# A four-layer recurrent model on eight cores: the first layer's setup and sweeps rearranged, with the skip term written into PSUM by ScalarE

## The chip, the cores and the metric

The kernel runs on the 8 cores of one Trainium2 chip. Each core computes one block of 512 tokens by itself; the weights are the same on all. The metric is the device time of the slowest core, in microseconds (us), as the median of several executions. Less is better.

## What is computed

The reference runs four layers, each a sequence mixer and a feed-forward part. The change touches only layer 0, and in its setup the preparation of a butterfly for layer 3. Layer 0's mixer is a recurrence over time with the gated output fed back:

```python
def step(carry, inp):
    state, y_prev = carry
    xBC_t, dt_t, z_t = inp
    xBC = silu(xBC_t + y_prev @ W_rxbc.T)
    dtr = silu(dt_t + y_prev @ W_rdt.T)
    ...
    dt = jax.nn.softplus(dtr + dt_bias)
    dA = jnp.exp(dt * A)
    state = state * dA[:, :, None, None] + dt[:, :, None, None] * x_h[:, :, :, None] * B_hn[:, :, None, :]
    y = (state * C_hn[:, :, None, :]).sum(-1) + D_param[None, :, None] * x_h     # the skip term
    g = y.reshape(B, D_SSM) * silu(z_t)
    ms = jnp.mean(gg * gg, axis=-1, keepdims=True)
    yn = (gg * jax.lax.rsqrt(ms + EPS)).reshape(B, D_SSM) * norm_w
```

Beside it stands a mixture of 8 experts (128 to 512 to 128, one expert picked per token), whose sum gates the mixer's output. Layer 3 uses a butterfly of nine stages on its up and down weights; seven of them stay within blocks of 128 and are folded into the weights during layer 0's setup, by matmuls.

## The kernel before

Because each step feeds on the last one's output, the kernel iterates instead: it computes all 512 steps as a chunked scan (four chunks of 128) with the previous guess of `y` fed back, seven times over. These are the sweeps. Sweeps 0 and 1 are in bf16 ("low"), sweeps 2 to 6 in fp32; sweep 0 has nothing to feed back. Sweeps 2 and 3 use three bf16 parts of the feed-back weights (`w_r`), 4 to 6 two.

Each engine has its own program, in the order of the code; engines meet at semaphores. `need(engine, name, k, i)` waits for the i-th signal of that name in sweep k. Setup (`setup_stage`) and the sweeps (`recurrence`) are stages with a barrier behind each.

**A sweep on TensorE** (`sweep`, lines 663 to 796): `feed_back(0)` (16 matmuls of 256 columns with two parts), the small dt matmuls (line 699), `feed_back(1)`; two small sums of `lda` into bank 4 (lines 707, 708); `log_decays(c)` for four chunks (line 716) into banks 0 and 1; transposes of B into bank 4 (`bT`), B times C (line 729), transposes of x; `chunk_state` (745), `e` (758), then for each half q `own_chunks(q)` (769) and `past_chunks(q)` (778), then `mean_square(q)` (785).

**The fill.** The experts' matmuls are 68 units (36 up, 32 down), of two 512-column fp32 passes each. They are dealt out over places of a sweep by a table written by hand, `FILL`: "head" behind `feed_back(1)`, "cross" behind the last `log_decays`, "own" between the two halves, "tail" behind `past_chunks(1)` and ahead of the first mean square, "after" between the two mean squares. Behind finished up-units ScalarE takes a Relu (`hidden`, line 862), at the same place in its own order.

**A sweep on VectorE:** from the dt matmul a chain of small instructions to `lda`; four pre-activations (line 983); the copy of the small sums (991), for which the transposes into bank 4 wait; `Gm` (996), `dtx` and `dtxe` (1005, 1006); the state chain of `S` and `GM` (1011 to 1023); then for each half the skip (`with_skip`, line 1029, two instructions that add D times x to the PSUM result), `past_added` (1036, 1039) and the gate (1044); at the end the normalization into `Yb` (1055, 1059).

**ScalarE** has the exponentials and logarithms, two table loads a sweep (881, 887), four Silus (886), four decays (895), `bT` (893), `E` (899), Square (914), Ln and Exp of the norm (917, 919). **POOL** has `lda_upto` (834), `lda_rep` (836), the experts' inputs `xe` (815) and the last two parts of `w_r` (844, 849), which it makes in sweep 0 with one copy from ScalarE (904).

**Setup.** The butterfly runs as 14 groups of four blocks, up and down sides by turns: `make_mats` scales a swap matrix (ScalarE for the up side, line 234; POOL for the down side, line 236), `mix` multiplies (TensorE, 247) into one of three banks by turns, `move` adds (VectorE, 255). A block waits for the move three blocks before it. Between the groups stand the input norm, the routing of the experts (affinities, rank, picks), the projections, the taps of the convolution (449), and two rows of layer 3's position bias (332, 391).

## Time and profile before

| | us |
|---|---|
| median of 3 executions | 514.39 |
| lowest and highest | 512.69, 542.93 |
| the profiled execution | 513.35 |
| its span (slowest core, 4) | 511.4 |
| busy: TensorE, VectorE, ScalarE, POOL | 427.9, 345.2, 295.1, 188.7 |

A page of the profile gives each engine's busy time, the costliest groups of instructions with what they waited for, and the table in slices. Views of the trace give single stretches: a timeline lists instructions in order of time, with the engine's idle time ahead of one in brackets and what ended it. PE is TensorE, DVE is VectorE, ACT is ScalarE. The ends of matmuls are modelled, so a group can seem to overlap the next by some 0.15 us; starts are the better guide.

### The profile page before, as it was taken

The numbers are of one execution on the slowest core, as the hardware profiler recorded it, in microseconds if no ns is written. First come the engines' busy times: TensorE is split into PE (matmuls) and PEld (weight loads), VectorE is DVE, ScalarE is ACT, GpSimd is POOL, SyncE is SP. The second block draws the span as 40 slices with busy tenths as digits, with TensorE's granted clock in tenths as the row PEclk, the third lists the DMA queues.
The fourth block names the chain that finished last, engine by engine and source line by source line (L and its number), as shares of the span: only waits on it lengthen the run. The fifth ranks groups of instructions, "written<-read, shape, count | busy, mean of one in ns | idle before, by whom it ended". The sixth has DMA issues, their size and how long they took to land. (4 is left out here: it accounts for less than half of the span.)

```text
span 511.4 us, 8611 instructions; the slowest of 8 cores (505.2 to 511.4 us)
## 1 busy us (share of the span) xinstructions
PE 427.9 (84%) x2874; PEld 266.6 (52%) x2874; DVE 345.2 (68%) x920; ACT 295.1 (58%) x681; POOL 188.7 (37%) x211
## 2 busy tenths in 40 slices
PE   3768757879999898998965687799999968899994
PEld 2545633436666566665732345444666343577772
DVE  3594659585656778696965645467888144999994
ACT  4251873545526262626344255648999265899993
POOL 3213188212106061423306600170850013899950
PEclk9586857999999999999966879898999988999997
DMA  7942000830000000000003673166310003600000
GB/s 196 269 154 106 5 1 1 275 110 0 1 1 0 3 0 1 0 2 1 1 0 67 223 196 139 38 156 136 66 24 2 1 10 97 140 1 4 1 3 21
DMA packets 15025, 31.39 MB, mean 61 GB/s; under 512 B 4884, under 2 KB 9316, under 8 KB 14180
## 3 DMA queue, kind: packets, MB, share of 16 engines
q1 hardware_dynamic: 14980, 30.82, 21.8%
q8 instruction: 25, 0.41, 0.4%
q14 instruction: 20, 0.16, 0.1%
HBM read 28.84 MB, written 1.97 MB: 60 GB/s over the span
## 5 line engine op out<-in xcount | busy, mean ns | idle before, releaser
L1655 ACT ACTIVATE l_sc<-l_sc,l_nmax 128x512 f32<-128x512 f32 (+3 forms) x128 | 81.0, 636 | 6.2 <-DVE l_nmax L1720 5.9
L1720 DVE CUSTOM_DVE_ANT_0 l_sc<-bank,l_gb 128x512 f32<-128x512 f32 (+3 forms) x128 | 71.8, 585 | 7.4 <-PE bank L1597 6.7
L1604 PE MATMUL bank<-ident,l_sc 128*128 128x128 f32 x416 | 69.9, 282 | 5.1 <-ACT l_sc L1655 3.9
L1604 PEld LDWEIGHTS bank<-ident,l_sc 128*128 128x128 f32 x416 | 48.6, 142 | 25.9 <-ACT l_sc L1655 22.0
L1688 POOL TENSOR_TENSOR l_gb<-l_position_bias,l_gate 128x512 f32<-128x512 f32 x56 | 58.0, 1061 | 7.9 <-DVE l_nmax L1720 7.8
L834 POOL TENSOR_TENSOR l_lda_upto<-l_upto,l_lda 128x512 f32<-128x512 f32 x20 | 20.2, 1040 | 102.5 <-DVE l_lda L979 102.5
L1597 PE MATMUL bank<-k_stack,q_stack 96*128 96x512 bf16 (+3 forms) x128 | 43.2, 348 | 0.3 <-DMA k_stack<-l_parts_dram_k 0.3
L1584 DVE COPY l_PT<-bank 128x512 f32<-128x512 f32 (+3 forms) x64 | 37.7, 588 | 3.5 <-PE bank L1604 3.0
L653 PE MATMUL bank<-l_xe,l_position_bias 128*128 128x512 f32 x64 | 33.4, 655 | 0.0
L1582 ACT ACTIVATE l_PT<-bank 128x512 f32<-128x512 f32 (+3 forms) x64 | 32.0, 500 | 0.0
L1614 PE MATMUL bank<-l_PT,l_vm 128*32 128x128 f32 x832 | 29.6, 278 | 1.8 <-DVE l_PT L1584 1.8
L1498 POOL MEMSET l_vm<- 128x2048 f32 x2 | 3.6, 1809 | 71.8 <-POOLq L43 71.8
L661 PE MATMUL bank<-l_position_bias 128*128 128x512 f32 x64 | 30.1, 593 | 0.0
L236 POOL TENSOR_TENSOR l_GM<-l_act,l_coef 128x128 f32<-128x128 f32 x28 | 12.0, 449 | 38.3 <-PE bank L247 30.3
L914 ACT ACTIVATE l_t<-l_g 128x512 f32<-128x512 f32 (+1 forms) x14 | 8.7, 622 | 29.3 <-DVE l_g L1044 29.3
L688 PE MATMUL bank<-l_Yb,l_w_r 128*128 128x256 bf16 x208 | 24.7, 273 | 0.0
L1655 ACT ACTIVATION_READ_ACCUMULATOR l_sc<-l_sc,l_nmax 128x1 f32 x128 | 24.7, 193 | 0.0
L1614 PEld LDWEIGHTS bank<-l_PT,l_vm 128*32 128x32 f32 x832 | 20.9, 110 | 7.2 <-ACT l_PT L1582 4.0
L1023 DVE TENSOR_TENSOR l_GM<-l_decay,l_Gm 128x512 f32<-128x512 f32 (+1 forms) x28 | 23.5, 838 | 0.0
L1677 POOL TENSOR_TENSOR l_gb<-w_rel,w_slope 128x512 f32<-128x512 f32 x16 | 16.2, 1040 | 15.4 <-DVE l_nmax L1720 15.3
L688 PEld LDWEIGHTS bank<-l_Yb,l_w_r 128*128 128x128 bf16 x208 | 19.6, 98 | 3.1 <-DVE l_Yb L1059 0.8
L247 PE MATMUL bank<-l_g,l_GM 128*128 128x129 f32 x56 | 11.7, 354 | 9.3 <-ACT l_GM L234 3.8
(389 smaller groups left out, 959.3 us busy)
## 6 DMA issues: line engine op xcount, KB each, us to landing
l_position_bias<-l_bias_rows_dram SPq DMA_DIRECT2D x16, 448.0 KB, 6.6
l_position_bias<-in_w SPq DMA_DIRECT2D x2, 2048.0 KB
l_xe<-moe_pick SPq DMA_DIRECT2D x1, 2048.0 KB, 8.9
l_position_bias<-moe_coef SPq DMA_DIRECT2D x1, 2048.0 KB, 9.7
l_share<-l_share_dram SPq DMA_DIRECT2D x4, 512.0 KB, 6.2
q_stack<-l_parts_dram_q SPq DMA_DIRECT2D x2, 864.0 KB
k_stack<-l_parts_dram_k SPq DMA_DIRECT2D x6, 288.0 KB
l_parts_dram_q<-l_parts SPq DMA_DIRECT2D x6, 128.0 KB, 1.7
```

Of the source, the lines that this page charges most:

```text
L653: pe.matmul(bank[:, :], w["w1"][:, e, f * P:(f + 1) * P], w["xe"][:, e, :], start=(e == 0), stop=False)
L661: last = pe.matmul(ps[UP_BANKS[e % 2]][:, :], w["w2"][:, e, f, :], w["h"][:, f, :], start=(f == 0), stop=(f == FT - 1))
L688: last = pe.matmul(ps[n][:, HALVES[q]], w_r[:, part, h, p * P:(p + 1) * P], Yb[:, h, HALVES[q]], start=(h == 0 and part == 0), stop=(h == ...
L1023: dve.tensor_tensor(GM[:, c, :, :], decay[:, c, :, :], Gm[:, c, :][:, None, :].to_broadcast([P, NHM, P]), ALU.mult).then_inc(s["GM_done"], 1)
L1582: engine.activation(dst, src, ACT.Copy).then_inc(s["act_copied"], 1)
L1584: engine.tensor_copy(dst, src).then_inc(s[copier(n) + "_copied"], 1)
L1597: pe.matmul(ps[SCORE_BANKS[n % NBUF]][:, 0:k], stacks[0][:, g, c, i * P:(i + 1) * P], stacks[1][:, g, c, 0:k], start=True, stop=True).then ...
L1604: last = pe.transpose(ps[TURN_BANKS[n % NTURN]][:, j * P:(j + 1) * P], sc[:, n % RING_TILES, j * P:(j + 1) * P], mem["ident"][:, :])
L1614: last = pe.matmul(ps[OUT_BANK][cols, i * P:(i + 1) * P], vm[:, g, j, cols], PT[:, m % 2, c, j, :], start=False, stop=(g == GROUPS - 1 and ...
L1655: act.activation(sc[:, n % RING_TILES, 0:k], sc[:, n % RING_TILES, 0:k], ACT.Exp, scale=-1.0, bias=nmax[:, n:n + 1], accum_out=rsum[:, i, ...
L1688: pool.tensor_tensor(t["gb"][:, n % n_gate, :], bias(h, i), gate[:, i, h:h + 1].to_broadcast([P, NT]), ALU.mult).then_inc(s["pool_gated"], 1)
L1720: dve.tensor_tensor_reduce(sc[:, n % RING_TILES, 0:k], mem["ps"][SCORE_BANKS[n % NBUF]][:, 0:k], b, 1.0, 3e38, ALU.add, ALU.min, nmax[:, n ...
```

## The change

It keeps what is computed and changes who does it, where, and in which order.

- Butterfly: a pair of banks for each side, two blocks in a bank. A group waits only for its own side's previous step; `move` waits for pairs. The down side's mats of steps 3 to 6 (groups 7, 9, 11, 13) are made by ScalarE (activation) instead of POOL.
- Setup's order: affinity matmuls behind group 1; squares, picks and project(2) shifted; the mean shares bank 3 with the small results. ScalarE makes the first four `h` inputs and the first part of `w_r` before the picks' coefficients. The split of `w_r` into three parts and the first four products `xe` move from sweep 0 into setup. The load of `w2` is issued behind the picks' transfers.
- Sweeps: the skip is written by ScalarE, D times x, into the banks of the own chunks, and the own-chunk matmuls add onto it (start=False). The first add of the past chunks then reads that bank and covers all 256 columns of each half, with `E` zeroed once for the first chunk. The log-decays go one by one behind B times C and the x transposes. `mean_square(0)` goes ahead of "tail". A new place "fed" stands between `feed_back(0)` and the dt matmuls; "after" is gone; the counts change.

```diff
-BUTTERFLY_BANKS = (5, 6, 7)
+BUTTERFLY_BANKS = ((6, 7), (4, 5))
...
-                pe.wait_ge(s[crossed[side]], FT3 * k + b + 1)
-                if n >= len(BUTTERFLY_BANKS):
-                    pe.wait_ge(s["moved"], n - len(BUTTERFLY_BANKS) + 1)
                 if k:
-                    pe.wait_ge(s["moved"], block_of(k - 1, side, b) + 1)
+                    pe.wait_ge(s["moved"], block_of(k - 1, side, b | 1) + 1)
...
-            make_mats(pool, 5)
-            for g in range(7, GROUPS_OF_BLOCKS, 2):
-                make_mats(pool, g)
+            make_mats(pool, 5, False)
+            pool.wait_ge(s["r_parts"], 1)
+            pool.tensor_tensor(w_raw, w_raw, m["w_r"][:, 0, :, :], ALU.subtract).then_inc(s["r_parts"], 1)
...
+            pool.wait_ge(s["r_parts"], 3)
+            pool.tensor_tensor(m["w_r"][:, 2, :, :], w_raw, m["w_r"][:, 1, :, :], ALU.subtract).then_inc(signal["rest"], 1)
+            pool.wait_ge(signal["pick_spread"], 16)
+            for e in range(FT):
+                pool.wait_ge(signal["t_ready"], e + 1)
+                pool.tensor_tensor(w["xe"][:, e, :], w["xe"][:, e, :], w["h"][:, e, :], ALU.mult).then_inc(signal["xe_done"], 1)
+            pool.wait_ge(s["row_mm"], 2)
+            pool.memset(m["E"][:, :, 0:P], 0.0)
...
-            make_mats(act, 6)
+            make_mats(act, 6, True)
+            make_mats(act, 7, True)
+            act.wait_ge(s["scaled"], 2)
+            for h in range(2):
+                last = act.activation(m["w_r"][:, 0, h, :], w_raw[:, h, :], ACT.Copy)
+            last.then_inc(s["r_parts"], 1)
+            act.wait_ge(s["xh_done"], 1)
+            for e in range(FT):
+                hidden_input(act, w, e).then_inc(signal["t_ready"], 1)
...
             row_moved(0)
-            make_mats(act, 8)
+            make_mats(act, 8, True)
+            make_mats(act, 9, True)
             row_moved(1)
...
+            act.wait_ge(s["r_parts"], 2)
+            act.activation(m["w_r"][:, 1, :, :], w_raw, ACT.Copy).then_inc(s["r_parts"], 1)
+            for g in range(10, GROUPS_OF_BLOCKS):
+                make_mats(act, g, True)
...
-FILL = {0: dict(cross=1, own=4, tail=4, after=3), 1: dict(head=3, cross=2, own=3, tail=4, after=2), 2: dict(head=3, cross=2, own=1, tail=4, after=1),
-        3: dict(head=3, cross=1, own=1, tail=3), 4: dict(head=3, cross=1, own=1, tail=3), 5: dict(head=3, cross=1, own=1, tail=3), 6: dict(head=3, cross=1, tail=3)}
-PLACES = ("head", "cross", "own", "tail", "after")
+FILL = {0: dict(cross=4, own=5, tail=6), 1: dict(fed=1, head=3, cross=3, own=4, tail=3), 2: dict(fed=1, head=3, cross=2, own=3, tail=3),
+        3: dict(fed=1, head=2, cross=1, own=2, tail=2), 4: dict(fed=1, head=2, cross=1, own=1, tail=2), 5: dict(fed=1, head=2, own=1, tail=2),
+        6: dict(head=2, cross=1, own=1, tail=2)}
+PLACES = ("fed", "head", "cross", "own", "tail")
...
                     feed_back(0)
+                    fill(k, "fed")
...
-                log_decays(0)
-                log_decays(1)
-
                 need(pe, "act_done", k, 1)
...
                 last.then_inc(s["g_mm"], 1)
+                log_decays(0)
...
                 last.then_inc(s["xT_mm"], 1)
+                log_decays(1)
                 log_decays(2)
                 log_decays(3)
...
                 def own_chunks(q):
-                    need(pe, "decay_done", k, 3 + q)
+                    need(pe, "skip_done", k, q + 1)
...
-                                             start=True, stop=True, skip_group_check=True)
+                                             start=False, stop=True, skip_group_check=True)
...
+                mean_square(0)
                 fill(k, "tail")
-                mean_square(0)
-                fill(k, "after")
                 mean_square(1)
...
                 for q in range(2):
+                    need(act, "decay_done", k, 3 + q)
+                    for j in range(2):
+                        last = act.activation(own_bank(q, j), av[:, X_T[j], HALVES[q]], ACT.Copy, scale=m["d_skip"][:, j:j + 1])
+                    last.then_inc(s["skip_done"], 1)
+                for q in range(2):
                     need(act, "e_mm", k, q + 1)
...
-                def with_skip(q):
-                    need(dve, "intra_mm", k, q + 1)
-                    for j in range(2):
-                        last = dve.scalar_tensor_tensor(g[:, j, HALVES[q]], av[:, X_T[j], HALVES[q]], m["d_skip"][:, j:j + 1], own_bank(q, j), ALU.mult, ALU.add)
-                    last.then_inc(s["skip_done"], 1)
-
...
-                    dve.tensor_tensor(g[:, :, cols], g[:, :, cols], E[:, :, cols], ALU.add).then_inc(s["t_add"], 1)
+                    dve.tensor_tensor(g[:, :, HALVES[q]], E[:, :, HALVES[q]], ps[q][:, :].rearrange("p (j t) -> p j t", j=2), ALU.add).then_inc(s["t_add"], 1)
```

## Rows read from the trace of the kernel before

**Rows 1.** All cores: the slowest, its span and mean granted clock.

```profile
core 4: 511.4 us, clock 0.904
```

**Rows 2.** Stretches of core 4, sweeps 0 to 6: length, busy by engine, granted clock, DMA.

```profile
core 4: us, PE busy (x) PEld busy (x) DVE busy (x) ACT busy (x) POOL busy (x), PEclk, DMA share, GB/s
63.74:96.19 32.45, 22.54 (x89) 10.62 (x89) 22.22 (x37) 16.66 (x30) 20.92 (x15) 0.74 0.18 66
96.19:121.46 25.27, 21.52 (x125) 11.45 (x126) 17.71 (x42) 12.62 (x25) 4.80 (x5) 1.00 0.40 112
121.46:152.21 30.75, 30.08 (x182) 19.40 (x179) 19.21 (x45) 14.42 (x28) 4.80 (x5) 1.00 0.00 1
152.21:180.47 28.26, 26.02 (x168) 17.75 (x166) 20.30 (x46) 12.35 (x24) 8.12 (x8) 1.00 0.00 1
180.47:207.86 27.39, 25.14 (x158) 16.97 (x158) 20.92 (x47) 12.35 (x24) 9.39 (x9) 1.00 0.00 1
207.86:235.24 27.38, 25.13 (x158) 16.96 (x158) 20.94 (x47) 12.35 (x24) 9.41 (x9) 1.00 0.01 1
235.24:261.06 25.82, 22.55 (x139) 15.21 (x139) 20.27 (x47) 13.12 (x25) 9.41 (x9) 0.97 0.00 1
```

**Rows 3.** Timelines around sweep 6: start, us, engine, line, count, [idle before <-releaser].

```profile
231.64 1.13 PE L785 MATMUL bank<-l_t,ones 128*128 128x256 f32 x4 [1.53 <-ACT l_t L914]
...
235.24 0.36 PE L699 MATMUL bank<-l_w_rdt,l_Yb 128*128 128x8 bf16 x8 [0.72 <-DVE l_Yb L1059]
...
237.20 2.74 PE L661 MATMUL bank<-l_position_bias 128*128 128x512 f32 x6
...
240.14 1.96 PE L716 MATMUL bank<-l_lda_upto,l_after 128*128 128x512 f32 x4
...
240.75 0.18 DVE L991 COPY l_small<-bank 128x32 f32<-128x32 f32 x1
...
248.12 0.38 ACT L899 ACTIVATE l_E<-bank 128x256 f32<-128x256 f32 x1 [1.57 <-PE bank L758]
...
251.67 0.86 DVE L1029 SCALAR_TENSOR_TENSOR l_g<-l_act,l_d_skip,bank 128x256 f32<-128x256 f32 x2
```

**Rows 4.** Timeline of ScalarE, the end of setup.

```profile
42.99 0.59 ACT L420 ACTIVATE l_coefT<-bank 8x512 f32<-8x512 f32 x1 [6.74 <-PE bank L368]
...
52.05 0.59 ACT L391 ACTIVATE l_t<-bank 16x512 f32<-16x512 f32 x1 [5.49 <-PE bank L332]
...
54.75 2.91 ACT L513 ACTIVATE l_position_bias<-ln_xc,l_ln_b,l_ln_g 128x512 f32<-128x512 f32 x4
57.57 1.26 ACT L234 ACTIVATE l_GM<-l_act,l_coef 128x128 f32<-128x128 f32 x4
...
63.74 0.22 ACT L874 ACTIVATE l_dt_abs<-l_dt_raw 128x16 f32<-128x16 f32 x1 [1.21 <-PEq L43]
```

**Rows 5.** Timeline of TensorE in setup: the butterfly groups with idle time before them.

```profile
21.03 0.77 PE L247 MATMUL bank<-l_rs,l_GM 128*128 128x128 f32 x2 [1.19 <-POOL l_GM L236]
...
27.34 0.47 PE L247 MATMUL bank<-l_g,l_GM 128*128 128x129 f32 x2 [1.88 <-ACT l_GM L234]
...
36.31 0.46 PE L247 MATMUL bank<-l_g,l_GM 128*128 128x129 f32 x2 [1.96 <-ACT l_GM L234]
...
40.45 0.46 PE L247 MATMUL bank<-l_rs,l_GM 128*128 128x128 f32 x2 [2.16 <-POOL l_GM L236]
```

**Rows 6.** VectorE timeline beside POOL; lines 1023 and 72: ns min/median/max.

```profile
54.92 0.93 DVE L255 SCALAR_TENSOR_TENSOR l_rs<-l_rs,l_coef,bank 128x128 f32<-128x128 f32 x3
...
L1023 DVE TENSOR_TENSOR l_GM<-l_decay,l_Gm x28: 676/682/1753, 75.0 to 250.7; 128x512 f32<-128x512 f32 x20, 128x512 bf16<-128x512 f32 x8
...
L72 ACT ACTIVATE ln_rs<-ln_rs x8: 416/416/417, 7.6 to 414.0; 128x256 f32<-128x256 f32 x8
```

**Rows 7.** Timelines of TensorE and POOL in sweep 0.

```profile
70.95 4.94 POOL L815 TENSOR_TENSOR l_xe<-l_xe,l_position_bias 128x512 f32<-128x512 f32 x4
...
72.27 2.07 PE L653 MATMUL bank<-l_xe,l_position_bias 128*128 128x512 f32 x2
...
87.48 2.79 PE L653 MATMUL bank<-l_xe,l_position_bias 128*128 128x512 f32 x6
```

More of the change, by code:

```diff
@@ L232, in make_mats @@
                 dst = mats[:, 2 * (k % 2) + side, b, :]
-                if side == UP:
-                    engine.activation(dst, swap[:, st, :], ACT.Copy, scale=scale).then_inc(s["crossed_up"], 1)
+                if by_act:
+                    engine.activation(dst, swap[:, st, :], ACT.Copy, scale=scale).then_inc(s["crossed_up" if side == UP else "crossed_late"], 1)
                 else:
@@ L239, in mix @@
             for n, k, side, b, st in butterfly_blocks(g):
-                pe.wait_ge(s[crossed[side]], FT3 * k + b + 1)
-                if n >= len(BUTTERFLY_BANKS):
-                    pe.wait_ge(s["moved"], n - len(BUTTERFLY_BANKS) + 1)
+                if side == DOWN and k >= ON_GPSIMD:
+                    pe.wait_ge(s["crossed_late"], FT3 * (k - ON_GPSIMD) + b + 1)
+                else:
+                    pe.wait_ge(s["crossed_up" if side == UP else "crossed_down"], FT3 * k + b + 1)
                 if k:
-                    pe.wait_ge(s["moved"], block_of(k - 1, side, b) + 1)
+                    pe.wait_ge(s["moved"], block_of(k - 1, side, b | 1) + 1)
                 elif side == DOWN:
                     pe.wait_ge(s["across"], 2 * FT3)
-                pe.matmul(ps[BUTTERFLY_BANKS[n % 3]][:, 0:width(side)], mats[:, 2 * (k % 2) + side, b, :], (up if side == UP else down)[:, b, 0:width(side)],
+                pe.matmul(mixed_at(side, b), mats[:, 2 * (k % 2) + side, b, :], (up if side == UP else down)[:, b, 0:width(side)],
                           start=True, stop=True).then_inc(s["mixed"], 1)
@@ L253, in move @@
                 new = state if k < INNER - 1 else f["up_inner"] if side == UP else f["w_down"]
[L254 removed]
+                dve.wait_ge(s["mixed"], block_of(k, side, b | 1) + 1)
                 dve.scalar_tensor_tensor(new[:, b, 0:width(side)], state[:, b, 0:width(side)], coef[:, side, OWN, st, b:b + 1],
[L256 removed]
+                                         mixed_at(side, b), ALU.mult, ALU.add).then_inc(s["moved"], 1)
         @block.sync
@@ L275, in _ @@
             sp.dma_start(onehot[:, :], A["bucket_onehot"]).then_inc(s["rows_loaded"], 16)
-            for dst, src in w["loads"][MIX_FIRST:]:
+            for dst, src in w["loads"][MIX_FIRST:-1]:
                 sp.dma_start(dst, src).then_inc(signal["experts_loaded"], 16)
@@ L282, in _ @@
             sp.dma_start(w["xe"][:, :, :], pick_dram.partition_broadcast(P)).then_inc(signal["pick_spread"], 16)
+            for dst, src in w["loads"][-1:]:
+                sp.dma_start(dst, src).then_inc(signal["experts_loaded"], 16)
             sp.wait_ge(signal["ct_done"], 1)
@@ L828, in add_expert @@
                 pool.tensor_tensor(w["gff"][:, :], (w["gff"] if e else w["xn"])[:, :], w["tmp"][e % 2], ALU.add).then_inc(s["summed"], 1)
-            w_raw, w_r = (w["cbc"][:, 0:2, :], sweeps[0]["w_r"]) if w is not None else (None, None)
             for k, m in enumerate(sweeps):
@@ L902, in sweep @@
                         hidden_input(act, w, e).then_inc(routed["t_ready"], 1)
-                    act.wait_ge(s["rest"], 1)
-                    act.activation(sweeps[0]["w_r"][:, 1, :, :], w["cbc"][:, 0:2, :], ACT.Copy).then_inc(s["mid"], 1)
                     for e in range(FT + 2, NE):
-                        act.wait_ge(s["xe_done"], e - 1)
+                        act.wait_ge(routed["xe_done"], e - 1)
                         hidden_input(act, w, e).then_inc(routed["t_ready"], 1)
@@ L914, in sweep @@
                     act.activation(t1[:, :, cols], g[:, :, cols], ACT.Square).then_inc(s["sq_done"], 1)
-                    filled(k, "after" if q else "tail")
                     need(act, "ms_mm", k, q + 1)
```

69 lines of the change are left out of this document (28 added, 41 removed).

## Prediction

> **What bounds the kernel now.** I read the view of all cores first, then the table of the page in 40 slices, then busy time by stretches, then the timelines of each engine at the seams. All cores end together and the slowest, core 4, has a span of 511.4 us; the profiled execution took 513.35 us, so 1.95 us lie around the span [rows 1]. The diff touches only layer 0: its setup, and seven sweeps of the recurrence, which end with the output matmul at 261.06 us. The rest of the span runs the same code before and after and is taken as fixed.
>
> Setup takes 63.74 us and the sweeps 197.32 us [rows 2]. I cut the sweeps where TensorE starts the small dt matmuls (line 699); sweep 0 starts at its first activation. In sweeps 2 to 6 TensorE is busy for 30.08, 26.02, 25.14, 25.13 and 22.55 us of 30.75, 28.26, 27.39, 27.38 and 25.82 us; in sweeps 0 and 1 for 22.54 of 32.45 and 21.52 of 25.27 us [rows 2]. So from sweep 2 on a sweep is TensorE's work plus its gaps. In sweeps 3 to 5 there are just two, each named in its row: 1.53 us ahead of the second mean square (the first one stands behind the "tail" units, so ScalarE gets to the second half's Square late), and 0.72 us ahead of the dt matmuls, waiting for VectorE's `Yb` [rows 3]. VectorE is busy 20.3 to 20.9 us of those sweeps: it isn't the bound, but it sets when the first Square can start.
>
> In setup ScalarE ends last. It waits 6.74 us for the coefficient transposes and 5.49 us for the second bias row, then works without a break to its last table load at 62.5 us; the barrier takes 1.2, and the first activation of sweep 0 starts at 63.74 [rows 4]. What comes late is TensorE, which walks the butterfly in order and stands idle 1.19, 1.88, 1.96 and 2.16 us in four groups [rows 5].
>
> **The setup part.** Now block n of the butterfly waits for the move of block n-3 (three banks), inside its own group. With a bank pair for each side a group of four waits only for the same side's previous step. The four idles (7.19 us) [rows 5] are of this kind, or wait for mats that POOL makes late. Against that, the affinity matmuls now stand behind group 1 and behind `ln_c`; that is one group, 1.6 to 2.1 us at the clock of that stretch, and VectorE's routing chain comes about 1.2 us later, but the two projections come as much earlier. I let 5.5 of the 7.2 us arrive at the second bias row, so that row moves from 52.05 to about 46.5.
>
> Behind it ScalarE has, now, the row (0.5), two weight copies (1.1), four inputs `h` (2.91), two groups of mats (2 x 1.26), two table loads and two Silus (3.6): 10.5 us [rows 4]. After: the row, one 128x1024 copy (1.06), four groups of mats (5.04), loads and Silus: about 10.3 us. The `h` inputs and the first copies go into today's waits of 6.74 and 5.49 us, with the groups 7 and 9 (2.5 us): 6.5 us into 12.2, covered; without that cover they would cost their length. The last six butterfly groups take TensorE 8.7 us now and VectorE ends 9.1 us after they begin, so ScalarE stays last by a hair. Behind the last copy POOL has a subtraction of twice 512 columns (about 2.5 us) and four products, 4.94 us in all [rows 7]: 7.5 us from 47 us on, ends near 55 and is also no bound. SP issues `w2` behind the picks, some 7 us of transfer that nothing needs before the first fill. Setup: -5.5 us, from -2 (half the idles come back as waits for ScalarE's mats, six groups at 1.2 GHz need 12.3 us in place of 8.7) to -7.5.
>
> POOL's new work lies beside VectorE's moves. The trace shows what that does: line 1023, which reads two operands from SBUF, takes 0.68 us alone and up to 1.75 us while POOL works. The moves read one from PSUM; at 54.92 us, beside POOL, three of them still take 0.93 us [rows 6]. The Trainium skill, "GPSIMD Engine Reference", section "Key points", says that POOL shares its SBUF interfaces with VectorE and contends with instructions that have two SBUF inputs. By that rule too the moves go free, and the taps, which do have two, were to lose if they met the added work; they are over by then.
>
> **The sweep part.** (a) VectorE drops four skip instructions a sweep, each pair 0.86 us busy and 0.78 from start to start [rows 3]: 1.6 us. Its first add goes from 0.42 to about 0.69 us, as it now covers 512 columns: net 1.3. ScalarE gains four 128x256 writes into PSUM. No such write is in the trace; the nearest row, 128x256 from SBUF to SBUF, is 0.42 us [rows 6], so 1.6 us, put between its fourth decay and its `E`, for which it now waits 1.57 us [rows 3]. Hidden. It may cost up to 0.9 us each, bound by the 128x512 activations, before `E` is late for the past-chunk matmuls. The Trainium skill, "ScalarE: Activation LUTs", "Step-by-step: what each stage is for", calls PSUM the lower-latency destination for ScalarE; by that rule the writes would be shorter still and the sum the same.
>
> (b) With the mean square ahead of "tail", the 1.53 us gap is covered by two or three units of the fill (0.86 us each: 2.58 for the three ahead of the small sums) [rows 3]. (c) A "fed" unit covers the 0.72 us gap. (d) The new order costs something: `bT` shares bank 4 with the small sums, and so waits for their copy on VectorE, which stands behind four pre-activations and starts at 240.75, 5.51 us behind the dt matmul. Today three head units and two log-decays fill TensorE until the copy is there: its log-decays start at +4.90 and take 1.8 us [rows 3]. With two head units and the log-decays moved behind, TensorE is through at +4.90 - 0.86 = 4.0 to 4.15 and waits until +5.8: a new gap of 1.6 us in sweeps 4 to 6, and 0.75 in sweep 3, whose feed-back has a third part.
>
> (e) Units move. Counted from dt to dt ("fed" belongs to the sweep that it stands in front of), there are now 12, 14, 11, 8, 8, 8 and 7; after 16, 14, 12, 8, 7, 5 and 6.
>
> Sum, in us:
> - sweep 2: 30.08 + 0.86 = 30.95, for 30.75: +0.2
> - sweep 3: 26.02 + 0.75 + 0.1 = 26.9, for 28.26: -1.35
> - sweep 4: 25.14 - 0.86 + 1.6 + 0.1 = 26.0, for 27.39: -1.4
> - sweep 5: 25.13 - 3 x 0.86 + 1.6 + 0.85 (no "fed" unit ahead of sweep 6) = 25.0, for 27.38: -2.35
> - sweep 6: the second mean square starts 22.4 us behind dt in place of 22.95: -0.5
> - sweep 1: a Relu (0.6) now stands ahead of its Silus, on the chain through the table load to the decays that TensorE waits for: +0.6
> - sweep 0: four more units. Three more "cross" units run at 1.2 GHz in part (one took 2.07 us there, three 2.79 at 2.4 GHz) [rows 7] and push the state chain by 3.3 us; its "own" units wait for POOL's experts 4 to 7 (1.24 us each alone) [rows 7], so the tail units start at about 88.4 to 89 where it is 87.48 now. POOL's first four products and both subtractions are gone from this stretch, so VectorE's four products of decays, 1.43 to 1.75 us each there against 0.68 alone, come down and absorb the 3.3. Six tail units follow: +0.5, from -2 to +6.
>
> Sweeps together -4.3 us. Without the skip's removal Square(0) would come 0.5 us too late for the mean square in each late sweep, so the skip's removal is worth 1 to 3 us of this, not the 9 us by which VectorE gets shorter.
>
> 513.35 - 5.5 - 4.3 = 503.5 us. The median of the runs is 1 us above the profiled one; the forecast for the median is 503.5 and I leave that 1 us in the range.
>
> **Rivals.** Sweeps alone: ScalarE gets 5.04 us of mats for POOL, and with late mats setup ends where it does now, within 2 us. Then 513.35 - 1 - 4.3 = 508. For it: ScalarE's tail is as long as before; against: its waits of 12 us. Chance 0.22. Setup alone: the gap behind the small copy and the heavier sweep 0 eat the sweeps' gain: 513.35 - 5.5 = 508, sweep 0 at its upper bound. Chance 0.17. The slower side: TensorE stays at 1.2 GHz in sweeps 0 and 1. The mean granted clock is 0.74 in sweep 0 and 1.00 from then on [rows 2]; 30 units at 2.07 in place of 0.86 us are 36 us, less the gaps of 13.7 us that these sweeps have, +22: 526 us. It decides from eight such units on, where 8 x 1.2 = 9.7 us take back the gain. Against it: the fill gets denser in sweep 0, and today its tail units already run at the upper level [rows 7]. Chance 0.06. Both parts pay: 0.55.
>
> **Numbers.** The likeliest case is 503.5, by itself 498 to 509. The range takes in both single-part cases and the lower bounds: 497 to 511. A change under 2% (10.3 us) is about what a measurement of this kernel can't tell from none, and that bound, 504.1, lies within my likeliest case: faster 0.52 (most of the 0.55 and a little of the others), same 0.42, slower 0.06.
>
> **What would show it.** Setup: the first activation of sweep 0 at 58 us in place of 63.74, TensorE's gaps in the butterfly gone. Sweeps: no gap ahead of the second mean square; one ahead of `bT` of 1.6 us in sweeps 4 to 6; 26.0 us for sweep 4. Wrong if ScalarE's PSUM writes take over 0.9 us, if POOL's products hold sweep 0, or if the granted clock falls in sweeps 1 to 6.

## The result and the profile after

| us | before | after |
|---|---|---|
| median, first comparison | 513.88 | 509.23 |
| ratio with its 95% interval | | 0.9871 [0.9838, 0.9904] |
| the profiled execution | 513.35 | 502.72 |
| its span, slowest core | 511.4 | 500.9 |
| second comparison (`a1_after`): median | 514.3 | 508.62 |
| ratio | | 0.9898 [0.9881, 0.9915] |
| there: span of the median core | 508.0 | 499.4 |
| there: span of the slowest of eight | 512.3 | 506.9 |
| busy: TensorE, VectorE, ScalarE, POOL | in the table ahead | 426.0, 327.9, 311.0, 182.4 |

The kernel is 1.0 to 1.3% faster. (One of the six executions, at 532.81 us, had four cores at a clock near 0.83; such slow executions are left out of every ratio here.) The profiled execution flatters the kernel: its time is 502.72 us, while four others took 507.96 to 509.28. In these most cores still end at 496 to 501 us, but one or two end at 505.9 to 507.5 with a mean clock of 0.91. The rows of the second comparison say the same, as medians over its executions: the median core gained 8.6 us, the slowest of eight only 5.4. So two questions stand: what was gained on an ordinary core, and what makes some cores late. For the second the evidence is indirect, as no core that late was profiled: the slowest are at 500.9 and 504.1 us in the two profiles of the changed kernel.

The stretches of the changed kernel, core 5, cut as [rows 2] are:

```profile
core 5: us, PE busy (x) PEld busy (x) DVE busy (x) ACT busy (x) POOL busy (x), PEclk, DMA share, GB/s
49.87:82.26 32.39, 25.08 (x96) 11.36 (x97) 16.88 (x33) 17.16 (x33) 10.83 (x9) 0.79 0.53 152
82.26:110.34 28.08, 24.53 (x124) 12.46 (x125) 16.31 (x38) 14.62 (x30) 4.80 (x5) 0.88 0.00 1
110.34:141.25 30.91, 30.54 (x183) 20.13 (x182) 17.91 (x41) 15.77 (x31) 4.80 (x5) 1.00 0.01 1
141.25:168.52 27.27, 26.11 (x166) 17.66 (x165) 19.18 (x43) 14.14 (x28) 9.41 (x9) 1.00 0.00 1
168.52:194.94 26.42, 24.66 (x157) 16.59 (x156) 19.16 (x43) 14.15 (x28) 9.40 (x9) 1.00 0.00 1
194.94:222.15 27.21, 24.73 (x152) 17.19 (x152) 18.47 (x42) 13.96 (x28) 8.12 (x8) 0.94 0.01 2
222.15:249.49 27.34, 23.84 (x137) 15.92 (x137) 18.53 (x43) 14.91 (x29) 9.40 (x9) 0.94 0.00 1
```

Read the clock column. Before, it was 1.00 from sweep 1 to 5 and 0.97 in sweep 6. Here it is 0.88 in sweep 1 and 0.94 in sweeps 5 and 6, and these sweeps are the ones that miss the forecast. Setup ends at 49.87 us in place of 61.87 on the same core.

The same sweep 5 on two cores of this execution shows what happens there. TensorE's timeline, core 2:

```profile
199.80 0.38 PE L732 MATMUL bank<-l_lda,ones 128*128 128x16 f32 x2
201.81 0.52 PE L703 MATMUL bank<-ident,l_act 128*128 128x128 f32 x3 [1.64 <-DVE l_small L1008]
202.17 1.06 PE L750 MATMUL bank<-l_act 128*128 128x128 f32 x8
203.06 1.02 PE L740 MATMUL bank<-l_lda_upto,l_after 128*128 128x512 f32 x2
```

and core 5:

```profile
198.76 0.37 PE L732 MATMUL bank<-l_lda,ones 128*128 128x16 f32 x2
200.77 0.81 PE L703 MATMUL bank<-ident,l_act 128*128 128x128 f32 x3 [1.64 <-DVE l_small L1008]
201.37 1.92 PE L750 MATMUL bank<-l_act 128*128 128x128 f32 x8
203.08 1.62 PE L740 MATMUL bank<-l_lda_upto,l_after 128*128 128x512 f32 x2
```

Both wait 1.64 us for the copy of the small sums, the new wait ahead of the B transposes. Behind it core 2 goes on at 2.4 GHz; on core 5 the same eight matmuls take 1.92 in place of 1.06 us, which is the 1.2 GHz level. The mean granted clock of the sweep is 1.00 on core 2 and 0.94 on core 5, its length 25.55 and 27.21 us. I call this a fall of the clock; it costs 1.66 us each time. Over both profiled executions of the changed kernel, 13 of 48 of the sweeps 4 to 6 have one: 3, 3 and 2 in sweeps 6, 5 and 4 of the first execution, 3, 1 and 1 in the second; 11 of them on cores 0, 1 and 5, and not in every sweep of these. The kernel before has none in 24. The Trainium skill, "TensorE: Matmul & The Clock Gate", Part 1, says that the lower level is the default, which activity releases, and that how many matmuls of the same kernel run at it differs from run to run; the two timelines agree with the second part, as even the cores of one execution differ.

Where the time went, as means over the cores (8 of before, 16 of the two profiled executions after), cut as above:

| us | before | after | change | forecast |
|---|---|---|---|---|
| setup | 60.7 | 51.1 | -9.6 | -5.5 |
| sweeps 0 and 1 | 57.45 | 60.56 | +3.1 | +1.1 |
| sweeps 2 to 6 without falls | 139.6 | 135.8 | -3.8 | -5.4 |
| falls in sweeps 4 to 6 (13 x 1.66 / 16) | 0 | 1.4 | +1.4 | 0 |
| sum, at the end of layer 0 | | | -8.9 | -9.8 |

On a mean core the sum came out close by luck: setup gave 4.1 us more than forecast, and the sweeps 5.0 us less. What can make a core late comes on top: sweep 1 is 26.3, 28.1 or 30.4 us long, by core and chance, where it was 25.27 on all eight. And the code behind layer 0, which the forecast took as fixed, isn't equal on all cores: from the output matmul to the end it takes 247.4 to 252.0 us in these two executions (249.2 to 253.4 before). Core 0 of the first has three falls and still ends at 497.8 us, below its median core, as that rest takes it 247.5.

### The profile page after: what moved, and what is told of

Same layout as the page of the kernel before. It is cut to its first block and busy times, and to the rows that moved or that the text cites. A ratio compares the mean times of both kernels' runs of the same rounds, so it can differ in the third digit from the quotient of the medians.

```text
span 500.9 us, 8612 instructions; the slowest of 8 cores (496.5 to 500.9 us)
## 1 busy us (share of the span) xinstructions
PE 426.0 (85%) x2874; PEld 265.0 (53%) x2874; DVE 327.9 (65%) x892; ACT 311.0 (62%) x725; POOL 182.4 (36%) x196
## 5 line engine op out<-in xcount | busy, mean ns | idle before, releaser
L1613 PEld LDWEIGHTS bank<-ident,l_sc 128*128 128x128 f32 x416 | 47.7, 140 | 26.9 <-ACT l_sc L1664 23.5
L1606 PE MATMUL bank<-k_stack,q_stack 96*128 96x512 bf16 (+3 forms) x128 | 42.6, 343 | 1.0 <-DMA k_stack<-l_parts_dram_k 1.0
L676 PE MATMUL bank<-l_xe,l_position_bias 128*128 128x512 f32 x64 | 34.5, 675 | 1.2 <-POOL l_xe L836 1.2
L1591 ACT ACTIVATE l_PT<-bank 128x512 f32<-128x512 f32 (+3 forms) x64 | 32.2, 503 | 0.0
L909 ACT ACTIVATE l_decay<-bank 128x512 f32<-128x512 f32 x28 | 16.3, 597 | 13.2 <-PE bank L740 13.2
L676 PEld LDWEIGHTS bank<-l_xe,l_position_bias 128*128 128x128 f32 x64 | 13.1, 217 | 16.4 <-issue 12.2
L1686 POOL TENSOR_TENSOR l_gb<-w_rel,w_slope 128x512 f32<-128x512 f32 x16 | 16.2, 1040 | 14.3 <-DVE l_nmax L1729 14.2
L1040 DVE TENSOR_TENSOR l_GM<-l_decay,l_Gm 128x512 f32<-128x512 f32 (+1 forms) x28 | 21.0, 750 | 0.0
```

What stands on the lines that cost most here:

```text
L676: pe.matmul(bank[:, :], w["w1"][:, e, f * P:(f + 1) * P], w["xe"][:, e, :], start=(e == 0), stop=False)
L1040: dve.tensor_tensor(GM[:, c, :, :], decay[:, c, :, :], Gm[:, c, :][:, None, :].to_broadcast([P, NHM, P]), ALU.mult).then_inc(s["GM_done"], 1)
L1591: engine.activation(dst, src, ACT.Copy).then_inc(s["act_copied"], 1)
L1606: pe.matmul(ps[SCORE_BANKS[n % NBUF]][:, 0:k], stacks[0][:, g, c, i * P:(i + 1) * P], stacks[1][:, g, c, 0:k], start=True, stop=True).then ...
L1613: last = pe.transpose(ps[TURN_BANKS[n % NTURN]][:, j * P:(j + 1) * P], sc[:, n % RING_TILES, j * P:(j + 1) * P], mem["ident"][:, :])
```

## The experiments

**The changed kernel again** (`a1_after`), timed beside the next three.

> The changed kernel as it is, beside the others on one chip. Its profile spans 500.9 us where four of five other executions took 508 to 509, each with one to three cores of about 507 us at a mean clock near 0.91 beside cores of 497 to 500. Theory A (the new wait of 1.64 us ahead of the B transposes lets TensorE fall to 1.2 GHz in some of the sweeps 1, 4, 5, 6, by chance on each core): again a median of 507 to 510, and in the profile some cores with a sweep of 28.1 us in place of 26.4, their clock low right behind that wait. Theory B (the slow cores lose it in setup or in the later layers): the sweeps are alike on all cores.

508.62 us, 0.9898 [0.9881, 0.9915]. Its slowest core in the profile, 5, has sweep 0 at 33.81, sweep 1 at 30.41 and sweep 6 at 27.36 us; core 4 has 32.04, 26.28 and 25.68, which is 7.6 us less, but a fall in sweep 4 (28.06) that core 5 has not. The two end 4.3 us apart (504.1 and 499.8), as core 5 has the shorter setup by 2.6. So the largest share of such a difference is sweeps 0 and 1 (5.9 us), not the late sweeps.

**The wait taken away** (`e1_decays_ahead`). Two log-decays back ahead of the B transposes, as before:

```diff
+                log_decays(0)
+                log_decays(1)
+
                 need(pe, "act_done", k, 1)
...
                 last.then_inc(s["g_mm"], 1)
-                log_decays(0)
...
                 last.then_inc(s["xT_mm"], 1)
-                log_decays(1)
```

> The changed kernel with two of the four log-decays back ahead of the B transposes. They fill the wait behind the copy of the small sums. Theory A: the wait of 1.64 us is gone in sweeps 4 to 6 (sweep 4 from 26.4 to about 24.9 us), the clock stays at 1.00 from sweep 2 on, all cores alike; median 497 to 501, so 8 to 11 us under the changed kernel. Theory B: only the wait itself goes, 1.5 us in each of three sweeps, 0.8 in one: median 503 to 505, single cores still 7 us longer than the others.

498.93 us, 0.9698 [0.9676, 0.9719]: 9.7 us less than the changed kernel beside it. All eight cores have 30.27, 26.24, 25.34, 24.57 and 24.60 us in sweeps 2 to 6, to 0.05 us, without one fall in 40 sweeps. Against the sweeps without falls (30.91, 27.27, 26.42, 25.55, 25.69) that is 4.8 us from the wait itself, although the log-decays only moved and all other work stayed. The median core's span went from 499.4 to 494.7 us, the slowest of eight from 506.9 to 497.1. So some 5 us more came off the slowest core than the wait itself is worth. The falls, up to three of 1.66 us on a core, are the likely reason; but it is argued, as no core of the changed kernel that ended at 505 us or later was profiled, and the code behind layer 0 varies by nearly as much. Sweep 1 got worse: 27.96 on five cores, 30.4 on three, none at 26.3. The three are those whose sweep 0 took 33.8 us, so how sweep 0 runs counts there too.

**The skip back on VectorE** (`e2_skip_vector`), the rest as changed:

```diff
-                for q in range(2):
-                    need(act, "decay_done", k, 3 + q)
-                    for j in range(2):
-                        last = act.activation(own_bank(q, j), av[:, X_T[j], HALVES[q]], ACT.Copy, scale=m["d_skip"][:, j:j + 1])
-                    last.then_inc(s["skip_done"], 1)
...
+                def with_skip(q):
+                    need(dve, "intra_mm", k, q + 1)
+                    for j in range(2):
+                        last = dve.scalar_tensor_tensor(g[:, j, HALVES[q]], av[:, X_T[j], HALVES[q]], m["d_skip"][:, j:j + 1], own_bank(q, j), ALU.mult, ALU.add)
+                    last.then_inc(s["skip_done"], 1)
```

> The changed kernel with the skip back on VectorE (two instructions a half, reading the own chunks' bank); all else as changed. My sum: VectorE's chain is 1.3 us longer, but TensorE is the bound, and only 0.5 us of it shows in each of sweeps 3 to 6 and about 1 us in sweeps 0 and 1: 1 to 3 us slower than the changed kernel. Rival (VectorE sets the pace of the sweeps): 1.3 us in each of seven sweeps, 9 us slower.

509.0 us, 0.989 [0.9862, 0.9917], against 508.62: not to be told apart by the slowest core. Without falls sweeps 4 to 6 are 26.86, 26.01 and 26.13 us against 26.42, 25.55 and 25.69: 0.45 us each; sweeps 2 and 3 are as before the edit. But the median core ends at 503.1 us for 499.4. Its profile shows where: layer 0 ends 3.7 us later on a mean core, 1.3 us by these three sweeps, 1.6 by more falls (14 in 24 sweeps, for 13 in 48) and 1.1 by a setup that the edit doesn't touch, less 0.4 in sweeps 0 and 1. With the skip on VectorE a second wait, of 0.5 us ahead of the first mean square, stands in these sweeps; whether it is why more of them fall was not tested.

**The skip alone on ScalarE** (`e3_skip_alone`), in the kernel before (the reverse edit, with `E` zeroed once, and nothing else).

> The kernel before with nothing but the skip moved to ScalarE (own-chunk matmuls add onto it, first add covers the whole half, E zeroed once). By my sum TensorE keeps its order and its fill, the mean square stands behind the tail units, so sweeps 2 to 6 gain at most the shorter end of VectorE's second half, 0 to 0.5 us each; sweep 0 up to 1.3: 511 to 514, ratio 0.995 to 1.0. Rival (the skip is the heart of the change): 505 to 507. ScalarE's four writes: 1.66 us from start to end as in the changed kernel, covered by its wait for E.

Its sweep 1 went from 25.27 to 25.63 us; sweeps 4 to 6 are 27.39, 27.39 and 25.82, those of before. Its timeline of TensorE, core 0, still has both gaps of [rows 3]:

```profile
201.44 1.13 PE L787 MATMUL bank<-l_t,ones 128*128 128x256 f32 x4 [1.53 <-ACT l_t L921]
...
205.04 0.35 PE L701 MATMUL bank<-l_w_rdt,l_Yb 128*128 128x8 bf16 x8 [0.72 <-DVE l_Yb L1060]
```

Its four executions took 513.96 to 553.64 us, so no ratio is given and I rest on the sweeps: on a mean core layer 0 ends at 257.9 us, for 257.8 before. VectorE gets free earlier and nobody uses it: the mean square stands behind ScalarE's place for the "tail" Relus, whoever adds the skip.

**The mean square alone ahead of the fill** (`e4_square_ahead`), in the kernel before:

```diff
+                mean_square(0)
                 fill(k, "tail")
-                mean_square(0)
                 fill(k, "after")
                 mean_square(1)
```

with ScalarE's Relus of both places moved behind both halves.

> The kernel before with nothing but the first mean square ahead of the tail units. The wait of 1.53 us ahead of the second mean square goes, but with the skip still on VectorE the first Square ends 0.9 us (sweeps 3 to 5) to 1.8 us (sweep 6) after TensorE is through with the second half's matmuls, so a wait of that length comes up ahead of the first one. Theory A (the two edits pay only together): sweeps 3 to 5 shorter by 0.5 to 0.8 us each (27.38 to about 26.7), the kernel by 1 to 3 us. Theory B (the order alone is the gain of the late sweeps): 1.5 us in each, 5 to 6 us in all.

516.23 us, 1.005 [1.0028, 1.0073]: 0.5% slower. Core 0 shows what became of the wait of 1.53 us. It stands ahead of the first mean square now, 0.51 us long in sweep 3, 0.78 in 4 and 5, and 1.62 in 6; the one ahead of dt is unchanged at 0.71. Sweeps 3 and 6:

```profile
170.19 1.13 PE L785 MATMUL bank<-l_t,ones 128*128 128x256 f32 x4 [0.51 <-ACT l_t L914]
...
250.07 1.13 PE L785 MATMUL bank<-l_t,ones 128*128 128x256 f32 x4 [1.62 <-ACT l_t L914]
```

The wait of 1.62 us is nearly as long as the changed kernel's of 1.64, and sweep 6 has no fall on any of the eight cores (25.9 us, clock 1.00). So the length alone doesn't decide.

Sweeps 3 to 5 gain (27.24, 26.63, 26.63 for 28.26, 27.38, 27.39), 2.5 us together. But sweep 0 is 33.9 for 32.2 and sweep 1 is 26.5 to 30.1 for 25.27, which takes back more. Why the two first sweeps grow was not tested apart; in sweep 1 the granted clock is 0.82 to 0.94 on seven cores, where it was 1.00 on all eight before, which goes with it but does not say why.

**A third unit in "head" in place of "fed"** (`e9_head_three`), in sweeps 3 to 5: this covers the wait with the fill in place of the log-decays.

```diff
-        3: dict(fed=1, head=2, cross=1, own=2, tail=2), 4: dict(fed=1, head=2, cross=1, own=1, tail=2), 5: dict(fed=1, head=2, own=1, tail=2),
+        3: dict(head=3, cross=1, own=2, tail=2), 4: dict(head=3, cross=1, own=1, tail=2), 5: dict(head=3, own=1, tail=2),
```

> The changed kernel with the fed unit of sweeps 3 to 5 put back into head (3 in place of 2); all else as changed. The wait ahead of the B transposes shrinks from 1.64 to 0.8 us in sweeps 4 and 5 (to 0 in sweep 3) while the 0.72 us ahead of the dt matmuls comes back. If only a long wait lets the clock fall, sweeps 4 and 5 are alike on all cores at about 26.3 and 25.5 us, with no 28.1 and 27.2 among them; sweep 6 keeps its wait and its two times (25.7 and 27.3). If any wait there does it, both times stay in sweeps 4 and 5.

502.94 us, 0.9757 [0.9698, 0.9816]. The wait in sweep 4 is what a third unit leaves of it (core 7):

```profile
180.83 0.52 PE L703 MATMUL bank<-ident,l_act 128*128 128x128 f32 x3 [0.78 <-DVE l_small L1008]
181.19 1.06 PE L750 MATMUL bank<-l_act 128*128 128x128 f32 x8
```

Its sweeps 2 to 6 sum to 135.4 us, against 135.8 without falls for the changed kernel: the unit shortens the wait but brings back the gap ahead of dt. None of 24 late sweeps has a fall, and the slowest of eight is at 501.2 us (for 506.9), the median core at 495.6 (for 499.4). The falls gone are worth 1.4 us on a mean core. The rest of the 3.8 lies mostly behind layer 0, in code that the edit doesn't touch: it takes 248.6 us on a mean core here and 250.5 in the two profiles of the changed kernel, while layer 0 ends only 0.7 us earlier. So this run agrees with the falls holding the slowest core up, and can't show it. It also leaves a question: sweep 6 keeps its 1.64 us wait here, and fell on none of eight cores, where the changed kernel had 6 of 16.

**What ails sweep 1** (`e5_relu_late`). With the decays ahead, core 0:

```profile
92.74 1.07 PE L740 MATMUL bank<-l_lda_upto,l_start_after 128*128 128x512 bf16 x2 [1.72 <-ACT l_decay L910]
93.60 4.26 PE L676 MATMUL bank<-l_xe,l_position_bias 128*128 128x512 f32 x6
```

and the windows of 4 us around it:

```profile
88.00:92.00 4.00, 2.29 (x20) 1.14 (x18) 2.26 (x5) 3.97 (x7) 3.95 (x5) 1.00 0.00 0
92.00:96.00 4.00, 3.15 (x5) 1.41 (x6) 2.59 (x8) 3.99 (x10) 0.00 (x0) 0.66 0.02 4
```

In sweep 1 the small bf16 matmuls leave TensorE idle half of the time while it waits for ScalarE's decays, and ScalarE is late because a "head" Relu now stands ahead of its Silus. Behind the stretch the fill runs at 1.2 GHz for most of its length. The next kernel has the Relu behind the decays:

```diff
-                filled(k, "head")
                 need(act, "preact", k, 1)
...
+                filled(k, "head")
                 filled(k, "cross")
```

> As e1_decays_ahead, and the Relus of the head units behind the decays on ScalarE in place of ahead of the Silus (matters in sweep 1 alone, 0.6 us). In e1 sweep 1 takes 28.0 us on five cores and 30.4 on three, where it was 25.3 on all cores before; TensorE's clock is 0.50 to 0.66 behind its wait of 1.72 us for the decays. Theory A (the 0.6 us Relu lengthens the stretch in which TensorE does little, and so lets the clock fall): sweep 1 falls by the 0.6 and loses the falls as well, 25.4 to 26.3 us on most cores, median of the kernel 494 to 497. Theory B (the falls have to do with how sweep 0 ends): sweep 1 only 0.6 us shorter, 27.4 and 29.8.

495.95 us, 0.963 [0.9587, 0.9673]. Sweep 1 is 25.83 us on five cores and 27.0 on three, for 27.96 and 30.4. Again the three are those with sweep 0 at 33.8 us. So both theories hold in part: the Relu's place, and how sweep 0 ended.

**The inputs of experts 4 and 5 made earlier** (`e6_inputs_early`). In sweep 0 the fill waits for POOL's `xe`, which waits for ScalarE's `hidden_input`. POOL and TensorE of the kernel with the decays ahead, core 5:

```profile
68.84 1.28 POOL L837 TENSOR_TENSOR l_xe<-l_xe,ln_sq 128x512 f32<-128x512 f32 x1 [7.93 <-ACT ln_sq L535]
...
71.84 5.49 PE L676 MATMUL bank<-l_xe,l_position_bias 128*128 128x512 f32 x6 [0.55 <-POOL l_xe L837]
```

The last edit and, in sweep 0, `hidden_input` for these two ahead of the `E` exponentials:

```diff
+                if w is not None and k == 0:
+                    for e in range(FT, FT + 2):
+                        hidden_input(act, w, e).then_inc(routed["t_ready"], 1)
```

> As e5_relu_late, and in sweep 0 the inputs of experts 4 and 5 on ScalarE ahead of the E exponentials, so that POOL starts its products before the four cross units are over (it starts at +15 us of the sweep in e1, idle for 7.9 us before, and TensorE's own units wait 0.60 and 0.55 us for it). Theory A (sweep 0 is held by POOL's products of experts 4 to 7): 1.5 to 4 us off sweep 0 (32.0 to 33.8 now). Theory B (the fill itself at 1.2 GHz holds it): under 0.7 us, and the chain of VectorE meets POOL's work and gets slower, up to 1 us lost.

493.46 us, 0.9577 [0.9523, 0.963]. Sweep 0 is 29.7 to 29.8 us on all cores, for 32.0 to 33.8; on core 5 POOL's product starts at 61.52 us, after an idle time of 4.37, where it was 68.84 and 7.93. Sweep 1 still has 25.83 on two cores and 27.3 to 27.5 on six.

**Units into the thin stretch of sweep 1** (`e10_units_in_wait`). The last edits and:

```diff
+                if k == 1:
+                    fill(k, "cross")
                 log_decays(2)
                 log_decays(3)
-                fill(k, "cross")
+                if k != 1:
+                    fill(k, "cross")
```

> As e6_inputs_early, and in sweep 1 alone the three cross units stand between the x transposes and the third log-decay, where TensorE waits 1.7 us for ScalarE's first decay. Theory A (the wait there lets the clock fall: in e6 sweep 1 takes 25.84 us on two cores and 27.3 to 27.5 on six): sweep 1 is alike on all cores and shorter than 25.84, at 24.8 to 25.6 us; median 490 to 492. Theory B (the falls of sweep 1 come from how sweep 0 ends): both times stay, median 493 to 494.

490.33 us, 0.9546 [0.953, 0.9562]: the fastest here, 4.5% below the kernel before and, by the two ratios, some 18 us below the changed one. Sweep 1 is 24.14 us on all eight cores. The same place on core 0:

```profile
90.43 2.79 PE L676 MATMUL bank<-l_xe,l_position_bias 128*128 128x512 f32 x6
93.06 0.59 PE L740 MATMUL bank<-l_lda_upto,l_start_after 128*128 128x512 bf16 x2
...
95.86 0.74 PE L796 MATMUL bank<-l_GM,l_dtx 128*64 128x128 bf16 x8 [0.82 <-ACT bank L918]
```

Three units at 2.4 GHz (2.79 us, where they took 4.26) fill what was a wait of 1.72 us. The median core is at 486.2, the slowest at 488.4 us: a spread of 2.2, for 7.5 in the changed kernel. One core still had sweep 0 at 32.5 us.

**Setup: the butterfly's old wait** (`e7_old_wait`). The changed kernel with the move of three blocks before it waited for, and the affinity matmuls ahead of group 1:

```diff
+                if n >= 3:
+                    pe.wait_ge(s["moved"], n - 2)
```

> The changed kernel with the butterfly's old wait added (each block waits for the move three blocks before it) and the affinity matmuls ahead of group 1 as before; banks, mats on ScalarE and all the rest as changed. The setup of the changed kernel ends at about 51 us (first activation of sweep 0), before at 60. Theory A (TensorE's four idles in the butterfly, 7.2 us, were the price of that wait, as I reckoned): setup ends at 56 to 59. Theory B (the gain comes from ScalarE's order and from the work moved into its waits): it ends at 51 to 53.

524.65 us, 1.0197 [1.0141, 1.0253]. Setup is 65.7 to 74.5 us (51 without the edit, 60.7 before), the sweeps are as changed. Both theories missed. It overshoots the kernel before for two reasons. Moves now signal by pairs, so that a wait for one block is a wait for two. And with the waits put back TensorE's work itself is longer: its 164 matmuls of setup are busy for 50.4 us on a mean core, for 36.7 in the changed kernel, and for only 42.6 on the one core that kept a mean clock of 0.95 (0.64 to 0.79 on the other seven). Core 1 has

```profile
38.54 0.46 PE L253 MATMUL bank<-l_g,l_GM 128*128 128x129 f32 x2 [2.62 <-ACT l_GM L237]
...
44.55 0.77 PE L253 MATMUL bank<-l_rs,l_GM 128*128 128x128 f32 x2 [4.03 <-issue]
```

**Setup: the down side's mats back on POOL** (`e8_mats_pool`), groups 7 to 13; ScalarE makes the even ones.

> The changed kernel with the down side's mats of groups 7, 9, 11 and 13 back on POOL, ahead of its subtractions; all else as changed. Theory A (moving them makes POOL free for the split of the weights and the four products, which else run behind the last group): setup ends at 57 to 60 us in place of 51, POOL last. Theory B (who makes the mats is indifferent, bank pairs are the gain): 51 to 53.

509.16 us, 0.9919 [0.9904, 0.9935]. Setup is 54 to 57.6 us, 4 more than with ScalarE. The end is now POOL's (core 3):

```profile
47.58 1.06 ACT L451 ACTIVATE l_w_r<-l_position_bias 128x1024 bf16<-128x1024 f32 x1 [5.69 <-POOL l_position_bias L322]
...
50.80 4.95 POOL L331 TENSOR_TENSOR l_xe<-l_xe,l_position_bias 128x512 f32<-128x512 f32 x4
...
56.92 0.22 ACT L888 ACTIVATE l_dt_abs<-l_dt_raw 128x16 f32<-128x16 f32 x1 [2.24 <-PEq L43]
```

The kernel's median hardly shows it: by the ratios (0.9919 and 0.9898) the two differ by 1 us. The median core's span does, 503.6 us for 499.4, while the slowest of eight is at 507.2 for 506.9: the late cores hide it. Sweep 1 is 26.3 us on all eight cores here, behind a sweep 0 of 33.3 to 33.6 on seven of them, with the Relu in the same place as in the changed kernel.

## Why the prediction was right and wrong

**Setup, direction and mechanism right, size off.** The working let 5.5 us arrive at the second bias row and put it at 46.5 us. It came at 39.08 (ScalarE, core 5):

```profile
39.08 0.59 ACT L408 ACTIVATE l_t<-bank 16x512 f32<-16x512 f32 x1 [3.18 <-PE bank L346]
39.58 1.04 ACT L451 ACTIVATE l_w_r<-l_position_bias 128x1024 bf16<-128x1024 f32 x1
40.52 4.77 ACT L237 ACTIVATE l_GM<-l_act,l_coef 128x128 f32<-128x128 f32 x16
45.31 1.28 ACT L454 ACT_TABLE_LOAD   x1
46.60 1.08 ACT L457 ACTIVATE l_zs<-bank 128x512 f32<-128x512 f32 x2
47.70 1.28 ACT L458 ACT_TABLE_LOAD   x1
49.87 0.22 ACT L888 ACTIVATE l_dt_abs<-l_dt_raw 128x16 f32<-128x16 f32 x1 [0.88 <-PEq L43]
```

The tail behind the row is 9.9 us to the end of the last load, near the 10.3 reckoned. The mis-sized term is the way to the row: the four idles of 7.19 us were summed, and the work between them kept its durations. But on core 4 of before, which I read, that work ran at 1.2 GHz in large part. Two of its 4 us windows:

```profile
16.00:20.00 4.00, 3.84 (x16) 3.03 (x14) 2.04 (x8) 0.86 (x2) 1.37 (x6) 0.50 0.94 307
...
44.00:48.00 4.00, 4.00 (x17) 3.31 (x16) 1.40 (x4) 1.75 (x5) 0.00 (x0) 0.50 0.05 10
```

With the idles gone, core 5 of after has this:

```profile
12.00:20.00 8.00, 7.37 (x32) 5.09 (x32) 4.77 (x19) 2.31 (x5) 2.61 (x10) 1.00 0.86 237
20.00:28.00 8.00, 7.09 (x39) 4.63 (x39) 8.00 (x22) 7.90 (x20) 0.00 (x0) 1.00 0.45 158
28.00:36.00 8.00, 5.86 (x30) 3.87 (x29) 8.00 (x19) 7.90 (x20) 4.92 (x5) 0.85 1.04 350
36.00:44.00 8.00, 8.00 (x32) 6.08 (x32) 4.63 (x18) 4.92 (x14) 3.31 (x2) 0.51 0.41 121
```

so the same matmuls got shorter too. These two cores are far apart, though: core 4 is the slowest of before, with a mean clock of 0.76 in setup, where the others have 0.83 to 0.97. Over the eight cores of the two first profiles, as means, TensorE's busy time in setup fell from 41.7 to 36.7 us for the same 164 matmuls, and its idle time from 19.0 to 14.3: nearly 5 us each. So cutting waits paid twice, and the term counted one of the two. The mean granted clock over all of setup did not rise (0.88 before, 0.86 after); what differs is which matmuls meet the low level. I had also read the slowest core of before (63.74) alone; its fastest ended setup at 58.7, and a mean core gained 9.6 us. The old wait and the mats on POOL confirm that both named causes count: the first undoes more than the whole gain, and so doesn't size it, the second 4 us of it.

**The new wait, foreseen; what follows it, not.** The term said 1.6 us ahead of the B transposes in sweeps 4 to 6, and the rows say 1.64. Without falls the late sweeps come near the forecast: 30.91, 27.27, 26.42, 25.55 and 25.69 us for 30.95, 26.9, 26.0, 25.0 and 25.3, 1.7 us more in all. The step that failed is the sum's silent premise that a wait costs its length. TensorE's clock was taken as 1.00 from sweep 1 on, "wrong if the granted clock falls in sweeps 1 to 6", and it fell: 13 times in 48, 1.66 us each. The same wait is in the variants with the skip on VectorE, with the old wait in setup and with the mats on POOL, and they have 14, 8 and 7 falls in 24 sweeps each: 42 in 120 over the five executions. The kernel with the decays ahead shows that the falls come with the wait, by taking it away: no fall in 40 sweeps, 4.7 us less on the median core and 9.8 on the slowest. That rare falls add up on some core, and so reach the slowest of eight in nearly every execution, is the likely account of the difference between these two numbers, but not a shown one. Two late cores were profiled in variants: core 3 with the mats on POOL (505.6 us) has three falls, core 6 with the skip on VectorE (507.0 us) only one, and a sweep 1 of 29.1 us.

**Sweep 1: +0.6 forecast, +1.0 to +5.1 measured.** The Relu ahead of the Silus was the right culprit, and it delays the decays; but the price was again taken as the delay alone. Even on the cores that stayed at 1.00 it is 26.27, not 25.9. The last kernels show the clock's part: with the Relu behind the decays it is 25.83 us at best, with units in the thin stretch 24.14, on all cores.

**Sweep 0: +0.5 forecast, +0.57 measured** in the mean (32.74 for 32.17), partly by luck: of VectorE's four products of decays, which were to come down from 1.43 to 1.75 us, two did (0.68 and 0.69 us on core 5) and two did not (1.43 and 1.75), and single cores range from 32.0 to 33.8 us. The experts' inputs on POOL that I named as holding it did: made earlier, they give 2.3 us and more.

**The skip, right in kind and near the low end.** The prediction put its removal at 1 to 3 us of the sweeps, about 0.5 in each late one, by making the early mean square worth having. Put back on VectorE, it costs 0.45 us in each of sweeps 4 to 6 and nothing in 2 and 3, 1.3 us together; what the additional falls add to that (1.6 us on a mean core) stood in no term. Alone it is worth nothing. The write itself was put at the 0.42 us of its nearest row, up to 0.9. It takes 466 ns:

```profile
L914 ACT ACTIVATE bank<-l_act,l_d_skip x28: 459/466/473, 59.0 to 237.3; 128x256 f32<-128x256 f32 x20, 128x256 f32<-128x256 bf16 x8
```

```profile
L935 ACT ACTIVATE l_rs<-l_rs x14: 416/416/417, 75.7 to 248.3; 128x256 f32<-128x256 f32 x14
```

So the rule of the Trainium skill that I had weighed there ("ScalarE: Activation LUTs", "Step-by-step: what each stage is for": PSUM as the lower-latency destination) does not show in this pair: the write to PSUM is 50 ns longer than the one to SBUF. The pair also differs in its scale operand, so the destination alone is not isolated. The measurement decides for this kernel, and the sum is the same.

**The gap ahead of dt** shrank from 0.72 to nothing in sweeps 1 to 5 of after; where no "fed" unit stands it is back ([rows 3] had the same):

```profile
222.15 0.35 PE L723 MATMUL bank<-l_w_rdt,l_Yb 128*128 128x8 bf16 x8 [0.72 <-DVE l_Yb L1070]
```

**The number and the rivals.** The median of 509.2 lies within the range of 497 to 511, but 5.7 us above the 503.5 that the working gives; that the profiled execution took 502.72 was luck. Two of the three signs of being wrong that the prediction named did come: POOL's products held sweep 0, and the granted clock fell. The gains of 4.7 and 5.7 us in the two comparisons are about half of the 9.8 forecast. No rival came true as described. The median lies close to the 508 of both single-part cases, but neither part was lost: setup gave more than forecast, and sweeps 2 to 6 kept 2.4 of their 5.4 us on a mean core. The nearest was the slower side's mechanism, TensorE at 1.2 GHz, in a place and a size I had not given it: in the late sweeps, by chance, on some cores.

**What stays open.** What the late cores of the executions without a profile lost, and where; why the code behind layer 0 takes 247.4 us on one core and 252.0 on another; why sweep 6 of the kernel with three head units has no fall at the same wait of 1.64 us; what grew in sweeps 0 and 1 with the mean square alone ahead; and whether the remaining spread of setup over the cores (50.1 to 53.5 us in the fastest kernel) can be taken out.

## What to carry to other kernels

Where a stretch is held by TensorE, price a new wait not by its length alone: the clock may fall behind it, and that it stood another wait as long, elsewhere, is no proof that it won't. Put movable work (here two log-decays, or three units of fill) into the wait even if nothing else gains. On several cores with the slowest as the metric, a cost that strikes one sweep in four can be paid in nearly every execution; compare all cores of the profile, stretch by stretch to the end of the kernel, and the profiled execution with the others, before trusting the one that happened to be profiled. And taking an instruction off an engine brings nothing until what stands next in the order, here the mean square behind the fill, is moved too.

## What the runs showed of the hardware

- A wait of TensorE inside a stretch in which it is otherwise busy (24.66 of 26.42 us) can be followed by the 1.2 GHz level on one core and not on another of the same execution. The waits of the kernel before (1.53 and 0.72 us) had no such effect in 24 sweeps, the wait of 1.64 us in 42 of 120. The difference doesn't lie in its length alone: a wait of 1.62 us ahead of the first mean square (`e4_square_ahead`, sweep 6) and one of 1.64 us in the changed kernel's own place, ahead of the B transposes (`e9_head_three`, sweep 6), had none on eight cores each.
- More waiting in setup went with longer matmuls, beside the waits' own length. For the same 164 matmuls TensorE is busy 41.7 us before, 36.7 after and 50.4 with the old wait put back. Windows with TensorE busy 3.8 to 4.0 of 4 us are at 0.50 on core 4 of before; on core 5 of after most are at 1.00, but one of the densest at 0.51.
- ScalarE's writes into PSUM, onto which matmuls then add, take 466 ns for 128x256 and are hidden in the late sweeps: four in 1.66 us behind the decays. In sweep 1 of the fastest kernel, where the other work got shorter, TensorE does wait 0.82 us for them.
